# Graph attention's first batch: masked rows, bias and column scores ahead of the last recurrent state's store; batch 3's rows by identity products

### Which function is being tuned?

```python
h = relu(layernorm(x));  x = x + L0(h)      # its last part: LSTM over windows of 4 rows, last state kept
h = relu(layernorm(x));  x = x + L1(h, adj)

def L1(h, adj):                             # graph attention
    Wh = h @ W
    s1 = Wh @ a1;  s2 = Wh @ a2
    e = s1[:, :, None] + s2[:, None, :]
    e = where(e >= 0, e, 0.2 * e)
    e = where(adj == 0, -inf, e)
    return softmax(e, -1) @ Wh
```

### What does the change do?

On VectorE, in the last LSTM tile, the copy of `v1` into bank 6, the statistics of batch 2, the four masked rows of batch 0 in the order 0, 2, 3, 1, its bias, and the column scores of batch 1 now stand ahead of the last store of the state (`h_high`, `h_low`); its `h_value` stands between the third and the fourth row. The VectorE pipeline is entered at step 3. ScalarE takes the rows in the same order in a step 2 that holds nothing else, no longer waits for the store, and applies the layernorm of batch 2 in step 3 between exponential rows. Batch 3's L0 rows come from `summed_rows` into bank 7 instead of from GpSimd's addition and four transposes; behind it TensorE runs 10 products on the identity into bank 5 instead of 18 into bank 7. GpSimd computes the scale of batch 3 before it waits for the last store.

```diff
--- before.py
+++ after.py
@@ -27,6 +27,8 @@
 MIX = 4
 AHEAD = 2
 ROWS_AHEAD = 3
+SUMMED = 4
+HEAD_ORDER = (0, 2, 3, 1)
 ATT_ROWS = 3
 EPS = 1e-5
 NEG = -1e30
@@ -502,12 +504,12 @@
                     pool.wait_ge(gat["t1"], b)
                     pool.tensor_tensor(HT, mixed(Chm, st, 0).bitcast(F32), mixed(Clm, st, 0).bitcast(F32),
                                        ALU.add).then_inc(gat["col"], 1)
-                if st.has(1) and st.from_(1, ROWS_AHEAD):
+                if st.has(1) and st.from_(1, SUMMED):
                     ln_scale(pool, st, 1, 1)
-            for b in range(ROWS_AHEAD):
+            for b in range(SUMMED):
                 ln_scale(pool, Step(b, b), 0, 1)
             pool.wait_ge(h_split, SUB[SKIP + 1])
-            pipeline(pool, 4, 4, 1, gat_step, first=ROWS_AHEAD)
+            pipeline(pool, 4, 4, 1, gat_step, first=SUMMED)
 
             pipeline(pool, 2, 2, 0, lambda st: ln_scale(pool, st, 0, 2))
 
@@ -701,7 +703,7 @@
             def back_to_rows(st, s):
 
                 b = st.b(0)
-                pe.wait_ge(s["col"], b + 1 if s is att else b + 1 - ROWS_AHEAD)
+                pe.wait_ge(s["col"], b + 1 if s is att else b + 1 - SUMMED)
                 if st.from_(0, 1):
                     pe.wait_ge(s["x_new"], b)
                 transposes4(0, [HT[:, c * P:(c + 1) * P] for c in range(CH)]).then_inc(s["t1"], 1)
@@ -747,7 +749,7 @@
                 mm.then_inc(s["pt_mm"], 1)
 
             def gat_step(st):
-                if st.has(0) and st.from_(0, ROWS_AHEAD):
+                if st.has(0) and st.from_(0, SUMMED):
                     back_to_rows(st, gat)
                 if st.has(4):
                     attend(st, gat)
@@ -807,7 +809,8 @@
                     summed_rows(AHEAD, 0)
                 row_scores(Step(b + 1, b + 1))
             pe.wait_ge(all_gates, SUB[SKIP + 1])
-            keep_busy(18, 7)
+            summed_rows(ROWS_AHEAD, 7)
+            keep_busy(10, 5)
             pipeline(pe, 8, 4, 4, gat_step, gat_between, first=AHEAD)
             pipeline(pe, 6, 2, 4, l2_step, first=7)
             keep_busy(19, 7)
@@ -1038,13 +1041,19 @@
                     b, r = st.b(2), st.ring(2, 2)
                     if c == 0:
                         act.wait_ge(gat["s1"], b + 1)
-                    act.wait_ge(gat["u"], 4 * b + c + 1)
+                    act.wait_ge(gat["u"], 4 * b + 1 + (c if b > 0 else HEAD_ORDER.index(c)))
                     act.activation(U[:, r, c, :], U[:, r, c, :], ACT.Prelu, bias=s1[:, r, c:c + 1], scale=1.0,
                                    alpha=SLOPE).then_inc(gat["lrelu"], 1)
 
+                if st.has(2) and st.b(2) == 0:
+                    for c in HEAD_ORDER:
+                        lrelu_row(c)
+                    return
                 if st.has(3):
                     exp_row(st, 3, 0, gat)
                     exp_row(st, 3, 1, gat)
+                if st.b(1) == AHEAD:
+                    ln_apply(act, st, 1, 1, 4)
                 if st.has(2):
                     lrelu_row(0)
                 if st.has(3):
@@ -1058,8 +1067,6 @@
                     pt_copy(st, 3, 0, gat)
                 if st.has(2):
                     lrelu_row(2)
-                    if st.b(0) == AHEAD:
-                        ln_apply(act, st, 0, 1, 4)
                     lrelu_row(3)
                 if st.has(3):
                     pt_copy(st, 3, 2, gat)
@@ -1096,7 +1103,6 @@
                         act.wait_ge(gat["ag_mm"], NB - 2)
                     l2_step(Step(k, k))
             row_col(1)
-            act.wait_ge(h_split, SUB[SKIP + 1])
             pipeline(act, 8, 4, 4, gat_step, gat_between, first=AHEAD)
             pipeline(act, 6, 2, 4, l2_step, first=7)
 
@@ -1408,8 +1414,26 @@
                         if last_pair(p, r) and s == 1 and k == 0:
                             ln_stats(dve, Step(1, 1), 0, 1)
                         if last_pair(p, r) and s == p - 1 and k == 1:
+                            dve.wait_ge(all_gates, SUB[SKIP + 1])
+                            dve.tensor_copy(bank[6][:, 0:P], gat_v1_row[:, :]).then_inc(gat["v1"], 1)
                             new_stream(2, 0)
-                        if p > 1:
+                            ln_stats(dve, Step(2, 2), 0, 1)
+                            dve.wait_ge(mask_ready, CH)
+                            dve.wait_ge(gat["proj"], 1)
+                            head = Step(AHEAD, AHEAD)
+                            u_row(head, HEAD_ORDER[0])
+                            dve.wait_ge(cell_tanh, SUB[SKIP + 1])
+                            u_row(head, HEAD_ORDER[1])
+                            u_row(head, HEAD_ORDER[2])
+                            h_value(p, r, s, k)
+                            dve.wait_ge(h_full, SUB[SKIP + 1])
+                            u_row(head, HEAD_ORDER[3])
+                            row_bias(head)
+                            soft_bias(head)
+                            column_scores(head)
+                            h_high(p, r, s, k)
+                            h_low(p, r, s, k)
+                        elif p > 1:
                             hat_part(hat_slot(p, r, s, k))
                             h_value(p, r, s, k)
                             h_high(p, r, s, k)
@@ -1448,6 +1472,26 @@
                                                  ALU.mult, ALU.add, s1[:, r, c:c + 1])
                 i.then_inc(gat["s1"], 1)
 
+            def u_row(st, c):
+
+                b, r = st.b(2), st.ring(2, 2)
+                dve.tensor_tensor_reduce(U[:, r, c, :], bank[2 + r][:, :], A[:, c, :], 1.0, NEG, ALU.add,
+                                         ALU.max, top[:, c:c + 1]).then_inc(gat["u"], 1)
+
+            def row_bias(st):
+                b, r = st.b(2), st.ring(2, 2)
+                dve.wait_ge(gat["s1"], b + 1)
+                dve.wait_ge(gat["u"], 4 * b + 4)
+                dve.scalar_tensor_tensor(out=ne_top[:, :], in0=top[:, :], scalar=-1.0, in1=s1[:, r, :],
+                                         op0=ALU.mult, op1=ALU.subtract).then_inc(gat["ne_top"], 1)
+
+            def soft_bias(st):
+
+                b, r = st.b(2), st.ring(2, 2)
+                dve.wait_ge(gat["ne_top"], b + 1)
+                dve.scalar_tensor_tensor(out=soft_b[:, r, :], in0=ne_top[:, :], scalar=SLOPE, in1=ne_top[:, :],
+                                         op0=ALU.mult, op1=ALU.min).then_inc(gat["bias"], 1)
+
             lstm_loop(dve, lstm_pair)
 
             def pt_copy(st, c, s):
@@ -1479,12 +1523,6 @@
 
 
             def gat_step(st):
-                def u_row(c):
-
-                    b, r = st.b(2), st.ring(2, 2)
-                    dve.tensor_tensor_reduce(U[:, r, c, :], bank[2 + r][:, :], A[:, c, :], 1.0, NEG, ALU.add,
-                                             ALU.max, top[:, c:c + 1]).then_inc(gat["u"], 1)
-
                 if st.has(2):
                     b, r = st.b(2), st.ring(2, 2)
                     dve.wait_ge(gat["proj"], b + 1)
@@ -1492,46 +1530,35 @@
                         dve.wait_ge(gat["pt_mm"], 4 * b - 4)
                     if st.from_(2, 1):
                         dve.wait_ge(gat["ne_top"], b)
-                    u_row(0)
-                if st.has(0) and st.from_(0, ROWS_AHEAD):
-                    new_stream(st.b(0), 0)
+                    u_row(st, 0)
+                if st.has(0):
+                    new_stream(st.b(0), 7 if st.b(0) < SUMMED else 0)
                     ln_stats(dve, st, 0, 1)
                 if st.has(2):
-                    u_row(1)
-                    u_row(2)
+                    u_row(st, 1)
+                    u_row(st, 2)
                 if st.has(1):
                     column_scores(st)
                 if st.has(2):
-                    u_row(3)
-                if st.has(1) and st.from_(1, AHEAD):
+                    u_row(st, 3)
+                if st.has(1):
                     b = st.b(1)
                     dve.wait_ge(gat["t2"], b + 1)
                     if st.from_(1, 1):
                         dve.wait_ge(gat["proj"], b)
                     dve.tensor_copy(NT, bank[1][:, :]).then_inc(gat["nt"], 1)
                 if st.has(2):
-                    b, r = st.b(2), st.ring(2, 2)
-                    dve.wait_ge(gat["s1"], b + 1)
-                    dve.wait_ge(gat["u"], 4 * b + 4)
-                    dve.scalar_tensor_tensor(out=ne_top[:, :], in0=top[:, :], scalar=-1.0, in1=s1[:, r, :],
-                                             op0=ALU.mult, op1=ALU.subtract).then_inc(gat["ne_top"], 1)
+                    row_bias(st)
                 if st.has(3):
                     pt_copy(st, 1, gat)
                 if st.has(2):
-
-                    b, r = st.b(2), st.ring(2, 2)
-                    dve.wait_ge(gat["ne_top"], b + 1)
-                    dve.scalar_tensor_tensor(out=soft_b[:, r, :], in0=ne_top[:, :], scalar=SLOPE, in1=ne_top[:, :],
```

(7 more changed lines are left out.)

### Where does the old version spend its time?

The page is one execution under the profiler, slowest core; times in us unless marked ns, Lnnn a source line. Parts: engine busy times, 40 slices in busy tenths (PEclk is TensorE's granted clock), DMA queues, the critical chain, the costliest instruction groups (busy, mean ns, idle before and its releaser), DMA issues.

```text
span 819.4 us, 12497 instructions
## 1 busy us (share of the span) xinstructions
PE 768.2 (94%) x3860; PEld 600.7 (73%) x3860; DVE 641.0 (78%) x1669; ACT 581.5 (71%) x1212; POOL 237.0 (29%) x734
## 2 busy tenths in 40 slices
PE   5999999999999999999979999989998988999996
PEld 4788887766888999888856666556777366888874
DVE  4888876698878888878789999976885666878773
ACT  4445554797766666765789999985775847787872
POOL 5554530000000000004056565345771033333310
PEclk9999999999999999999999999999999999999999
DMA  7600000000000000000000000001000000111011
GB/s 221 166 1 1 1 1 0 1 1 0 1 1 1 1 0 1 1 1 1 0 1 1 2 1 1 1 2 52 0 2 1 0 1 1 31 36 38 29 40 39
DMA packets 21467, 13.92 MB, mean 17 GB/s; under 512 B 749, under 2 KB 19866, under 8 KB 21402
## 3 DMA queue, kind: packets, MB, share of 16 engines
q1 hardware_dynamic: 21402, 13.13, 5.5%
HBM read 8.94 MB, written 4.19 MB: 16 GB/s over the span
## 4 chain that ended last, share of the span: by engine, by line
PE 66%; DVE 15%; ACT 10%; issue 7%; DMA 1%; POOL 1%; SPq 0%; DVEq 0%; ACTq 0%; POOLq 0%
PE bank L300 11%; PE bank L727 11%; PE bank L302 11%; PE bank L301 11%; ACT scratch_f L952 5%; PE bank L822 4%; PE bank L675 3%; PE bank L679 3%; PE bank L676 3%; PE bank L535 3%; PE bank L745 3%; DVE x_stream L1476 2%; DVE scratch_f L1460 2%; DVE scratch_f L1358 1%; DVE scratch_r L1659 1%
## 5 line engine op out<-in xcount | busy, mean ns | idle before, releaser
L952 ACT ACTIVATE scratch_f<-bank,lstm_bias 128x512 f32<-128x512 f32 (+1 forms) x252 | 145.4, 638 | 24.0 <-PE bank L679 16.8
L267 POOL TENSOR_TENSOR ln_diff<-ln_stats 128x4 f32<-128x4 f32 x64 | 16.0, 250 | 436.1 <-DVE ln_stats L256 436.1
L293 ACT ACTIVATE scratch_f<-x_stream,ln_bias,ln_rstd 128x128 f32<-128x128 f32 x256 | 104.7, 483 | 13.5 <-POOL ln_bias L285 13.5
L727 PE MATMUL bank<-scratch_f 128*128 128x512 f32 (+3 forms) x256 | 95.9, 517 | 4.2 <-DVE scratch_f L1460 4.2
L300 PE MATMUL bank<-col_hi,scratch_r 128*128 128x512 f32 (+1 forms) x252 | 93.5, 371 | 4.3 <-ACT scratch_f L952 3.3
L302 PE MATMUL bank<-col_hi,scratch_r 128*128 128x512 f32 (+1 forms) x252 | 92.9, 368 | 0.0
L301 PE MATMUL bank<-col_lo,scratch_r 128*128 128x512 f32 (+1 forms) x252 | 92.8, 368 | 0.0
L300 PE MATMUL bank<-adjT_hi,scratch_r 128*128 128x512 f32 x192 | 79.7, 415 | 3.2 <-DVE col_lo L1312 2.2
L1025 ACT ACTIVATE scratch_f<-scratch_f,soft_bias 128x512 f32<-128x512 f32 (+3 forms) x128 | 80.7, 633 | 0.6 <-DVE soft_bias L1647 0.5
L727 PEld LDWEIGHTS bank<-scratch_f 128*128 128x128 f32 x256 | 46.2, 189 | 44.0 <-issue 37.1
L301 PE MATMUL bank<-adjT_lo,scratch_r 128*128 128x512 f32 x192 | 76.2, 397 | 0.0
(11 more groups left out here) (206 smaller groups left out, 1914.0 us busy)
## 6 DMA issues: line engine op xcount, KB each, us to landing
x_stream<-in_x SPq DMA_DIRECT2D x16, 256.0 KB, 4.9
out_x<-x_stream SPq DMA_DIRECT2D x16, 256.0 KB, 2.3
adj_rows<-in_adj SPq DMA_DIRECT2D x2, 1024.0 KB, 6.3
scratch_f<-in_L_gnn_Whh SPq DMA_DIRECT2D x1, 768.0 KB, 9.4
scratch_f<-in_L_gnn_W SPq DMA_DIRECT2D x2, 128.0 KB, 2.4
scratch_f<-in_L_gnn_Wqkv SPq DMA_DIRECT2D x1, 192.0 KB, 3.0
scratch_f<-in_L_gnn_Wg SPq DMA_DIRECT2D x2, 64.0 KB, 5.9
gat_w<-in_L_gnn_W SPq DMA_DIRECT2D x1, 64.0 KB, 1.7
```

The costliest lines, as they stand in the source:

```text
L293: i = act.activation(N[:, st.ring(lag, ring), c, :], X[:, bass.ds(b, 1), c, :].rearrange("p o d -> p (o d)"), ACT.Relu, bias=nbias[:, r, c ...
L727: mm = pe.matmul(bank[7][:, t0:T], N[:, r, c, :], PT[:, c, t0:T], start=(c == 0), stop=(c == CH - 1))
L952: i = act.activation(tile_view(TG[:, k, g, :], p), tile_view(bank[4 * k + g], p), ACT.Tanh, bias=lstm_bias[:, p - 1, g:g + 1], scale=1.0 i ...
```

### How long did it take before?

| | before |
|---|---|
| time, median of 3 (lowest to highest) | 822.47 us (822.43 to 822.75) |
| profiled execution, its own time | 821.12 us |
| span of the profile | 819.4 us, 12497 instructions |
| PE busy | 768.2 us (94%) |
| DVE busy | 641.0 us (78%) |
| ACT busy | 581.5 us (71%) |
| POOL busy | 237.0 us (29%) |
| chain that ended last | PE 66%; DVE 15%; ACT 10%; issue 7% |
| mean granted TensorE clock | 0.992 |

### What was expected?

VectorE was taken to bound the hand-over until TensorE takes over at the first attention product. Savings of 1.72, 0.60 and 0.2 us make 2.5; less 0.3, 2.2 us is saved: 820.3 us, range 819.3 to 822.3.

### What happened to the run time?

The kernel needs nearly the same time, 0.22% less.

| | before | after |
|---|---|---|
| time, median (lowest to highest), executions | 820.89 us (819.70 to 822.75), 20 | 818.52 us (816.91 to 822.41), 20 |
| ratio to before, 95% interval | | 0.9978 (0.9968 to 0.9989) |
| profiled execution: time, span, mean granted clock | 821.12 us, 819.4 us, 0.992 | 821.05 us, 819.3 us, 0.988 |

The changed kernel is faster by 0.11 to 0.32%. The ratio is worth 1.8 us of 820.89; the medians are 2.37 us apart (0.29%). Over 20 executions the kernel before has a median 1.58 us lower than the 822.47 us of its first three. The two profiled executions have almost the same span, so where the time went has to be read from distances inside them.

What follows compares the result with a forecast made beforehand.

Steps and rivals of the forecast that it cites:

- the level that it started from: The old kernel's time, 822.47 us from three executions, from which the forecast subtracted 2.2 us to reach 820.3 us.
- The sum of the path: VectorE's hand-over before step 3: 1.72 us blocked bias, 0.60 us idle and 0.2 us small copy go, 2.5 us together.
- Both engines blocking each other: Step 2: VectorE's bias took 1.87 us because it and GpSimd's batch 3 addition block each other reading SBUF; 1.72 us saved.
- The race in step 3: VectorE's bias begins 3.18 us after the statistics, GpSimd's batch 4 addition 3.32, so the bias just wins; its second part waits.
- the 0.4 us that the prediction had named for losing this race: If GpSimd's addition wins in step 3, the bias waits some 2 us; nothing is gained, or 0.4 us lost.
- its 822.9 us: Forecast time if the addition wins, TensorE's transposes come late and the state's store holds GpSimd; chance of slower 0.08.
- TensorE has slack here: At the hand-over TensorE exchanges four transposes for eight products and has slack; no cost was put down.
- What was taken off: Step 3: 0.3 us off the 2.5 for the bias's waiting second part and GpSimd's small operations against the state's value.
- GpSimd's small operations against the state's value: At the hand-over, GpSimd's small operations were to contend with VectorE's state value, within the 0.3 us taken off.
- The 2.2 us: Net saving at the hand-over, 2.5 us less 0.3 us, which the TensorE-bound rest of the kernel was to keep.

### Why was the prediction right about the path and missed the time?

**The main cause.** The forecast time failed by the level that it started from, 822.47 us for the old kernel, whose median over 20 executions is 820.89. The gain has another cause. The change shortens VectorE's path through the hand-over from 15.05 to 12.61 us, by 2.44 us, in both profiled executions of the changed kernel. The path is taken from the addition that makes the stream of batch 2, an instruction that both kernels reach 2.9 us behind the first operation of the last LSTM cell, to the bias operation of step 3 of graph attention, shortly before TensorE takes over the chain of waits. Two halves make the gain. Batch 3's rows by identity products take away a GpSimd addition beside which the bias operation of step 2 had taken 1.87 us instead of 0.16. The reordering fills 0.60 us in which VectorE waited for a tanh, and it moves the statistics, rows and scores ahead of the last store. With the identity products alone the kernel took 823.43 us (0.08 to 0.33% slower than before): the bias of the next step then ran into the addition of batch 4 and took 1.73 us. With the reordering alone it took 822.29 us (ratio 1.0014, 0.9999 to 1.0030): VectorE waited 2.23 us for the rows of batch 3. Both together gave 818.52 us against 820.89, ratio 0.9978 (0.9968 to 0.9989). TensorE's clock had a part in the losses of the two halves, with 10.2 and 6.8 us at its half level of 1.2 GHz around the hand-over against 3.4 in the old kernel; the waits of VectorE are read from one execution of each.

**The sum of the path: right.** The prediction added 1.72 us for the blocked bias, 0.60 us for the idle time and 0.2 us for a small copy moved into another gap, 2.5 us. Measured: 2.44 us.

**Both engines blocking each other: borne out.** The prediction read the 1.87 us of the bias as a wait for GpSimd's addition. In the profiled executions of five kernels (old and changed, each of them also with identity products in TensorE's idle pieces, and the old one with batch 3's rows by identity products alone) a VectorE operation of 128x4 elements with both inputs in SBUF met a GpSimd addition, took 1.64 to 1.88 us, and ended within 0.03 us of it; VectorE operations with one input in PSUM ran beside it at their usual 0.67 to 0.69 us. That agrees with the Trainium skill, "SBUF — State Buffer", section "Who interferes with whom": a VectorE instruction with two SBUF inputs contends with a GpSimd instruction that reads SBUF, and the pair of ports that they share is an exclusive lock.

**The race in step 3: called right, by a hair.** It was forecast from the old distances that the bias begins 0.14 us ahead of GpSimd's addition of batch 4. It did, by 0.18 us, in the changed kernel. With the identity products alone VectorE came 0.42 us late, and the bias ended 0.44 us later than in the old kernel, much like the 0.4 us that the prediction had named for losing this race. That the 823.43 us of this kernel lie near its 822.9 us is luck: the loss was 0.20%, some 1.6 us, and the 822.9 started from a level 1.6 us too high. The gain rests on 0.2 us there.

**"TensorE has slack here": the step of the mechanism that failed.** The prediction put nothing down for TensorE, which exchanges four transposes for eight products. TensorE has slack at the full clock and not at half of it. In both profiled executions of the changed kernel the granted clock was at 1.2 GHz for 6.8 us around the hand-over instead of 3.4, and all but the first 1.2 us of it, in the first of them, fell on TensorE's part of the chain: four transposes 1.09 us instead of 0.63, the row scores 1.71 instead of 0.86, four more transposes 0.85 instead of 0.44, the attention products 4.47 instead of 3.44. That is 2.75 us, which ate the 2.44: the bias of the next step stood 23.58 us behind the stream update of batch 2, against 23.27 before. TensorE had been idle ahead of it for up to 2.55 us at a time, waiting for ScalarE and VectorE. With 16 more products on the identity in those pieces the clock stayed at 2.4 GHz in steps 3 and 4, the bias stood at 21.29 us, and the kernel took 817.59 us, 0.30 to 0.57% less than before. The half level of TensorE's clock gate is described by the Trainium skill, "TensorE: Matmul & The Clock Gate", section "What's actually happening", as a gate that passes a share of the pulses according to how busy TensorE has lately been; the filled kernel agrees with that, with no half level in steps 3 and 4.

Not all of the 817.59 us is the filling. Both unfilled executions of the changed kernel also had 3.4 us at the half level near 632 us, in the third layer, which cost some 1.5 us; the filled execution lacked it, and so did the old kernel's two. Together the two stretches make the changed kernel's profiled execution 1.8 us longer from the stream update of batch 2 to the end than the old kernel's, and it has the same span only because it reached that update 1.87 us earlier.

The executions fall in two groups: of 30, ten have a mean clock of 0.990 or less and take 821.6 us in the median, twenty have 0.992 or more and take 818.35, 2.5 us less than the old kernel's at the same clock (820.9). That the twenty are free of 6.8 us at the half level at the hand-over follows for 15 of them from the mean clock and for none from a trace, as only the slower group was profiled. In the old kernel such a filling gave nothing (820.73 us, ratio 0.9996, 0.9982 to 1.0009); in the execution profiled first, its low stretch lay where the chain ran on VectorE.

**What was taken off: 0.3 us forecast, 0.45 measured at the full clock.** Of the 2.44 us, 1.99 are left at the bias of step 4 when TensorE's idle pieces are filled in both kernels. One part of the 0.3, GpSimd's small operations against the state's value, cost VectorE nothing: the state's value took its usual 0.69 us, and GpSimd lost 0.47. Transposes of batch 4 and the first attention products take 0.61 and 3.67 us instead of 0.44 and 3.44, right as the addition of batch 4 and the copy held by the second part of the bias end. That these two are the cause was not isolated.

**The time: the term that failed is the level.** The forecast was 822.47 - 2.2 = 820.3 us, range 819.3 to 822.3, and 818.52 was measured. The 822.47 us came from three executions that lay close together (822.43 to 822.75); twenty have 819.70 to 822.75 and a median of 820.89, so this term was 1.58 us too high. Why the first three lay high is not shown. That they could was visible: the old kernel's profiled execution had taken 821.12 us. From the level of 820.89 the same sum gives 818.7 us. That this is so close to 818.52 is partly luck. The 2.2 us were meant for every execution; measured were 2.37 us between the medians and 1.8 by the ratio, as an average over a faster group with 2.5 us and a slower one with nothing, and a second set of ten executions gave no change clear of noise (821.18 us, ratio 0.9983, 0.9964 to 1.0001).

The range was built from the possible outcomes of the change and left out how executions of one kernel differ. How much that is, the two profiled executions of the changed kernel show: the same instructions reached the stream update of batch 2 at 408.17 and at 410.60 us, and ended at 821.05 and 823.43. The difference arises in the first 32 us, while inputs and the adjacency matrix load; from there to the end VectorE is 2.3 to 2.4 us behind. For the old kernel's profiled execution and the new one's it is 1.8 us by 33 us into the span. The load of the adjacency matrix does not explain it: its median time to landing was 5.1 us in the execution that reached the stream update at 408.17 us and 5.6 in the one at 410.60, but over the eight profiled executions 5.5 to 5.7 us go with 408.13 and 408.22 us as well as with 410.20 and 410.60. Which transfer or wait holds the start stays open.

### What carries over to other kernels?

Where an engine waits in one step for a helper, look where the helper's next operation lands before counting the wait as saved: two removals that each moved a wait (0.2% slower, and no gain) shortened VectorE's path by 2.4 us together. A path on VectorE that gets shorter can hand its gain to TensorE's clock, so check the granted clock over the next two steps and fill the idle pieces there, not only ahead of the step. Close the sum to the end of the span as well: two profiled executions of the same length hid 1.87 us of an earlier start and 1.8 us of half-level clock, most of it 200 us behind the change. And a forecast of a fraction of a percent is made as a difference; the level of three executions was off by 1.6 us here, more than half of the gain, and the profiled execution, 1.3 us below them, had said so.

### What did the runs show of the hardware?

- What a half-level stretch costs depends on whose work the chain is at: 3.4 us of it cost 0.0 us where the chain ran on VectorE and 1.5 us where it ran on TensorE, in two executions of the kernel before (23.27 and 24.73 us from the stream update of batch 2 to the bias of step 4); 6.8 us cost 2.3 us in the changed kernel.
- The clock fell behind idle pieces of TensorE of at most 2.55 us in the changed kernel: idle from 417.54 to 420.09 us, half level from 420.45 us on.
- One and the same idle piece does not settle whether the clock falls. In the third layer TensorE waits 2.43 to 2.45 us for a batch normalization in all eight profiled executions. In five of them the clock fell to the half level for 3.4 us, 2.1 to 2.4 us after the wait had begun, and in three it stayed at 2.4 GHz. The half level cost 1.4 to 1.6 us there.
- When VectorE and GpSimd met over SBUF, GpSimd could lose too: the power operation in GpSimd's scale took 1.48 us beside VectorE's state value (0.69 us, its usual time) where it took 1.01 us in step 3.
